# Eleven products of zeros at the head of TensorE's program in a decoder block on eight cores

## What was changed

Ahead of everything else TensorE waits for the first memset of GpSimd and then issues eleven products of a 128x128 tile of zeros with 128x512 zeros, float16, into a PSUM bank of the second block that nothing uses yet. Nothing else changes, and no result depends on them.

```diff
+            keep_clock(11)
             turn_x(0)
             project_k(0)
             project_q(0)
```

## The program it belongs to

```python
x = x + attn(layernorm(x))      # gated linear recurrence, 16 heads of 16; conv over the sequence
x = x + xattn(layernorm(x), ctx, ctx)
x = x + ffn(layernorm(x))       # 8 experts, top 2 of 2 groups, and a shared one
# the head of attn, as far as the change reaches:
n = layernorm(x)                # x: (64, 64, 256)
k, v, q = n @ Wk.T, n @ Wv.T, n @ Wq.T      # 256 x 256 each
xc = silu(causal_conv(n, conv_w) + conv_b)
k, q = l2norm(k), l2norm(q)     # per head of 16
ig = sigmoid(xc @ Wig.T + b_ig)
```

## Where the time went without the edit

| what | value |
|---|---|
| three runs | 146.25, 146.52, 158.53 us |
| the profiled execution | 146.63 us, span 144.8 us on core 1, the slowest |
| spans of the cores | 144.6, 144.8, 144.2, 144.5, 144.2, 144.2, 144.1, 143.7 us |
| busy, core 1 | TensorE 88%, VectorE 79%, ScalarE 55%, GpSimd 31% |
| first work of TensorE, core 1 | 6.17 us after the span's start |
| second block's input first read, core 1 | 9.55 us, after 0.51 us of waiting for its DMA |
| granted clock in the records | 1.00 in every stretch from 0 to 120 us |

### Its profile

How to read it: one execution, slowest core, us unless ns; L and a number is a source line. 1 busy time by engine, 2 the same in 40 slices (tenths; PEclk the granted TensorE clock), 3 DMA queues, 4 the chain that set the end, 5 groups by cost and what they waited for, 6 DMA issues and landing times. The chain is left out here.

```text
span 144.8 us, 2959 instructions; the slowest of 8 cores (143.7 to 144.8 us)
## 1 busy us (share of the span) xinstructions
PE 128.0 (88%) x962; PEld 99.0 (68%) x962; DVE 114.6 (79%) x308; ACT 80.2 (55%) x183; POOL 45.0 (31%) x82
## 2 busy tenths in 40 slices
PE   0289999979798999987999999995999999999990
PEld 0167998858584655574887666763778888988880
DVE  0447698988899989899999998998965788437882
ACT  3149796569692958753246949763315324444420
POOL 6405001000024000042053100389985237686000
PEclk9999999999999999999999999999999999999998
DMA  5899999910000000000000000000000000001102
GB/s 130 180 268 323 327 348 318 319 41 0 0 0 0 0 5 0 0 0 7 0 0 0 0 5 0 0 7 0 2 0 5 2 0 0 5 0 36 40 1 72
DMA packets 3678, 8.83 MB, mean 61 GB/s; under 512 B 560, under 2 KB 2224, under 8 KB 3664
## 3 DMA queue, kind: packets, MB, share of 16 engines
q1 hardware_dynamic: 3376, 8.41, 19.0%
q10 hardware_dynamic: 288, 0.23, 0.5%
HBM read 8.12 MB, written 0.52 MB: 60 GB/s over the span
## 5 line engine op out<-in xcount | busy, mean ns | idle before, releaser
L447 POOL TENSOR_TENSOR work<-work 128x256 f16<-128x256 f32 x23 | 17.1, 753 | 18.2 <-ACT work L720 17.6
L1243 PE MATMUL bank_c<-wfd_h,work 128*128 128x256 f16 x84 | 17.6, 273 | 1.9 <-POOL work L447 1.9
L720 ACT ACTIVATE work<-work 128x256 f16<-128x256 f32 x27 | 11.1, 415 | 12.5 <-POOL work L440 6.2
L440 POOL TENSOR_TENSOR work<-work 128x256 f32<-128x256 f32 x17 | 13.8, 823 | 12.6 <-ACT work L704 11.1
L713 ACT ACTIVATE work<-bank_a 128x256 f32<-128x256 f32 x14 | 5.4, 382 | 11.8 <-PE bank_a L905 11.7
L1243 PEld LDWEIGHTS bank_c<-wfd_h,work 128*128 128x128 f16 x84 | 7.4, 97 | 5.3 <-POOL work L447 3.0
L428 POOL TENSOR_SCALAR work<-work 128x512 f32<-128x512 f32 x2 | 1.5, 750 | 30.5 <-ACT work L592 30.5
L1749 DVE SCALAR_TENSOR_TENSOR work<-work,bank_a 128x256 f32<-128x256 f32 x14 | 5.9, 419 | 6.3 <-ACT work L713 6.1
L905 PE MATMUL bank_a<-work,wfu_h 128*128 128x256 f16 x56 | 10.7, 272 | 0.0
L905 PE MATMUL bank_a<-work,wfg_h 128*128 128x256 f16 x56 | 10.7, 272 | 0.0
L905 PE MATMUL bank_b<-work,wfg_h 128*128 128x256 f16 x48 | 9.2, 272 | 0.0
(11 more groups left out here) (231 smaller groups left out, 376.1 us busy)
## 6 DMA issues: line engine op xcount, KB each, us to landing
stage<-in_wfg SPq DMA_DIRECT2D x2, 896.0 KB, 13.7
stage<-in_wfu SPq DMA_DIRECT2D x2, 896.0 KB, 15.5
stage<-in_wfd SPq DMA_DIRECT2D x2, 896.0 KB, 14.6
wqkv<-in_wqkv SPq DMA_DIRECT2D x2, 256.0 KB, 5.7
out_y<-x SPq DMA_DIRECT2D x4, 128.0 KB, 2.0
x_in<-in_x SPq DMA_DIRECT2D x3, 128.0 KB, 6.0
wgate<-in_wgate SPq DMA_DIRECT2D x1, 272.0 KB, 6.9
wqkv<-in_wqkv SPq DMA_DIRECT2D x2, 128.0 KB, 4.5
```

The costliest lines, as they stand in the source:

```text
L440: pool.tensor_tensor(ff_w[k % 2][i], src, wx[i], ALU.mult).then_inc(weighted.sem, 1)
L447: pool.tensor_tensor(hid_l[k % 2][i], hidden(i, k), hid_h[k % 2][i], ALU.subtract).then_inc(hid_low.sem, 1)
L720: act.activation(hid_h[k % 2][i], hidden(i, k), ACT.Copy).then_inc(hid_high.sem, 1)
L1243: ins = pe.matmul(down_columns(i, t), h[k % 2][i][:, tile(t)], w[:, k, :], start=first and (t == 0 or i == BLOCKS - 1), stop=last, skip_gr ...
```

## Expected

The slowest core was taken to set the time, with the head's gain limited by the second block's input and VectorE nearly full from there on. The sum was 146.5 - 0.8 = 145.7 us, range 144.8 to 146.5 us.

## Measured

The edit cost 11.2% of the run time.

The changed kernel takes 163.81 us (162.18 to 164.9, 4 runs) against 146.43 us (146.25 to 158.53, 4 runs). The ratio of 1.112, with a 95% interval of 1.102 to 1.123, leaves out runs, after and before (that of 158.53 us), in which one half of the chip was slower by itself. How often cores of the kernel before fall to a lower clock is part of what follows. The profiled execution took 162.18 us, with a span of 160.4 us on core 3.

A forecast was written before the change was run, and what follows sets the result against it.

The forecast's parts named there:

- The half rate that was to be removed: Head, TensorE on core 1: k products take 3.75 us and q 3.13 us, where eight of the same shape take 1.89.
- the last of the sum: Behind the head: VectorE is nearly full and shifts with its inputs, so the 0.8 us gain reaches the end.
- The strongest way to the other side: Head: zeros' products begin late or stay at half rate, first transposes come 0.5 us later, clock gains nothing; 147.0 us.
- The clock's early rise: Head, TensorE: the clock was expected to have risen by the first transpose at 6.17 us, or within the transposes.
- No delay from the zeros: Head: eleven products of roughly 0.43 us end at about 6.0 us, before the first transpose at 6.17, delaying nothing.
- A gain of 0.8 us where the clock stays: Whole kernel: 0.8 us taken as gain; perhaps 0.3 us on a core like 0, up to 1.3 on one like 1.
- the 3.5 us: Head, core 1: about 1.9 + 1.2 + 0.4 us in k, q and transposes, unneeded at 2.4 GHz; little reaches the end.

## Review

### Why the prediction was wrong

**What cost 17 us.** The main cause is a lower granted clock, 0.81 instead of 1.00, on pairs of cores from about 12 us to the end. What brought it on is that the first large products with real data (k and q of the first block, which the trace counts as eight matmuls each) ran at full rate straight away. A pair of neighbouring cores is called fallen here when both have a mean clock under 0.87: in the changed kernel 17 of 24 pairs fell in 6 runs, in the kernel before 14 of 72 in 18 runs. In the profiled run after the change the four cores that fell span 159.9 to 160.4 us and the four that did not 142.6 to 143.5. Since the slowest core sets the time, one fallen pair is enough, and no run of the changed kernel was without one.

**The half rate that was to be removed did work of its own.** The prediction counted the slow k and q products of before (3.75 and 3.13 us for 1.89) purely as a loss. The runs show that their real data at half rate kept most pairs from falling. With those two groups fed zeros in the kernel before, and nothing added, 17 of 32 pairs fell, in the profiled run 3.9 to 4.6 us behind the v products, and it took 162.19 us; the kernel before on the same chip had 9 of 44. With the eleven products kept and one product of zeros put before each real k and q product, 5 of 24 pairs fell on that chip, and the best run took 146.8 us.

**The step that failed** is the last of the sum: that from the head on "VectorE is nearly full and shifts with its inputs", so that everything behind moves by the head's gain. It took the granted clock of 1.00 in the rows of before for a property of the kernel. On core 3, from 60 to 100 us, VectorE was indeed the fuller engine before, busy for 37.87 us against TensorE's 36.76. At 0.81 TensorE is busy for 39.10 of the 40 us and VectorE for 34.24, so TensorE sets the time there. The strongest way to the other side was named as a late first transpose (147.0 us) and missed this wholly, as did the range. A run of 158.53 us among the three of before, 8% above the others, was there to be asked about, and was passed over: every later run of that kernel that took 158 us or more had a fallen pair.

**The clock's early rise: right, with a gap.** Core 3's k products went from 3.75 to 1.97 us, and its first four transposes, 0.66 and 0.69 us for two and two before, took 0.66 us together. On core 1, though, the clock rose during the zeros, fell to one half at about 8 us and came back by 11.6 us, so k took 3.65 us; core 4 was alike, with 3.36 us. The prediction left this out: eleven products end at 5.46 us on core 1, and TensorE was busy only 0.90 us of the 2 us from 6 to 8. Both pairs with such a core stayed at 1.00. That the half rate of one core is what kept them is likely, and was not tested by itself.

**No delay from the zeros: right.** They ended between 5.38 and 6.19 us on the eight cores. On cores 1, 3, 4 and 7 TensorE was then idle for 0.31 to 1.22 us until the first transpose, on core 3 for 0.46 us, in which it waited for VectorE. On cores 0, 2, 5 and 6 the transposes came right behind the zeros, at 5.86 to 6.26 us, each earlier than in the kernel before.

**A gain of 0.8 us where the clock stays: not shown.** In the profiled runs cores 0, 1, 4 and 5 spanned 144.6, 144.8, 144.2 and 144.2 us before and 142.6, 143.4, 143.5 and 143.3 after, 1.25 us less in the mean. Over all runs this does not hold: the 14 cores of pairs that stayed spanned 143.9 us in the mean with the change (142.6 to 145.4), the 116 such cores of the kernel before 144.0 (142.7 to 145.6). Only the three of the 14 with a mean clock of 0.998 or more were shorter, at 142.6, 142.9 and 143.3 us; the eleven that went to half rate for a while had 144.2 in the mean. That much of the 3.5 us would be lost in waiting for the second block is borne out: on core 0 its transposes began in two parts, the second at 13.56 us after 0.41 us of waiting for VectorE.

**How far a known limit explains it.** The page TensorE: Matmul & The Clock Gate of the Trainium skill, in Part 1, describes a peak-current limit that sets 13/16 of the clock while the load lasts, and that all-zero operands do not trip. The trace agrees: the lower clock is recorded as 0.8125, which is 13/16, it did not come back to 1.00 before the end, and k and q with zeros did not trip it at 12 us. The same section has a whole die fall, once a third core on it runs dense matmuls. Here the measurement decides otherwise: cores 2 and 3 fell while 0 and 1 of the same die stayed at 1.00 for 143 us (but for core 1's 3.4 us at one half), all four running the same matmuls.

**Still open.** That the cause is electric was not measured; the runs show only what data, rate and order do. Even full rate from the first real product on does not always bring the fall: with 36 products of zeros ahead, 19 of 24 pairs fell, and in its profiled run three pairs stayed with both cores at full rate in k. Why the kernel before falls in one pair of five, mostly late (a mean of 0.864 over 156.7 us is about 114 us at 0.81, so from some 43 us on), was not traced, as no profile caught it. A share of real work under two thirds in the first products was not tried.

### What to carry to other kernels

On all eight cores, look at every core's granted clock and count how many runs have a pair at 0.81 before and after a change to TensorE's head; a run some 8% above the rest is a reason to look whether the kernel sits near that edge. Raising TensorE's clock early gained nothing clear here (143.9 against 144.0 us on the cores that did not fall), and can cost 17 us if the first dense products with real data then start at full rate. Thinning those products with zeros took most of the extra falls away, but made the kernel no faster than it was (best run 146.8 against 146.21 us). Judge such a change by the number of fallen pairs, not by one profile.

### What the hardware showed unexpectedly

- The clock falls by pairs of neighbouring cores (0 and 1, 2 and 3, 4 and 5, 6 and 7): both cores or neither, in every run here whose clocks were recorded.
- The fall follows the first real products at full rate: k at 7.86 us, fall at 11.9; k at 12.94, fall at 17.1; v at 14.51, fall at 18.5; v at 15.63, fall at 19.6. By the clock records of all 22 fallen cores in the profiled runs of this case it comes 3.9 to 5.0 us behind the first of them. Once down, the clock did not come back to 1.00 in the remaining 140 us.
- Full-rate products with zeros streamed against real weights, 3.7 us of them, did not bring it down at that time. Products of zeros ahead raise the clock, but do not spare the real products behind them: with 36 of them 19 of 24 pairs fell.
- In the head the trace records a granted clock of 1.00 while matmuls plainly run at half rate (3.75 against 1.89 us for the same eight): until the first recorded change, the durations are what to trust.
